# Dropping semaphore waits already made, and four PSUM banks instead of two for the output blocks, in a post-norm transformer layer

### Which function is being tuned?

```python
def attn(x):                                  # x: 4 x 2048 x 4096, 32 query heads, one K/V head
    q = (x @ Wq).reshape(b, s, 32, 128)
    k, v = split(x @ Wkv)                     # 128 columns each
    scores = einsum('bqhd,bkd->bhqk', q, k) * 128**-0.5
    scores = where(causal, scores + slopes[h] * (kpos - qpos), -inf)
    return einsum('bhqk,bkd->bqhd', softmax(scores), v).reshape(b, s, h) @ Wo

def qlora(x, wq, A, B):                       # weight tiled 4 times along the input
    return x @ tile(wq, (1, 4)).T + 0.5 * (x @ A.T @ B.T)

def ffn(x):                                   # hidden 11008, rank 2
    return qlora(silu(qlora(x, w1q, a1, b1)) * qlora(x, w3q, a3, b3), w2q, a2, b2)

x = layernorm(x + attn(x))
x = layernorm(x + ffn(x))
```

### What was edited?

Two edits. `Em.emit` remembers for each engine the highest value that it has waited for on each semaphore, and leaves out a wait for that value or a lower one. And the blocks of the output projection and of the down projection take four PSUM banks in turn (the third and fourth of ps_big, P4, P5) instead of P4 and P5.

```diff
+        self.last_wait = {}
...
+        lw = self.last_wait.setdefault(e, {})
+        waits = {k: v for k, v in waits.items() if lw.get(k, -1) < v}
+        for k, v in waits.items():
+            lw[k] = v
         self.cnt[key] += inc
         tok = (key, self.cnt[key])
         self.ops[e].append((waits, fn, key, inc))
...
-            pso = P4 if do % 2 == 0 else P5
-            pn = "P4" if do % 2 == 0 else "P5"
+            pso = [ps_big[:, 1024:1536], ps_big[:, 1536:2048], P4[:], P5[:]][do % 4]
+            pn = ["G2", "G3", "P4", "P5"][do % 4]
...
-                    mm = e.matmul(pso[:], WA[sl][:, 128 * (c % 16):128 * (c % 16) + 128],
+                    mm = e.matmul(pso, WA[sl][:, 128 * (c % 16):128 * (c % 16) + 128],
```

More of the change, by code:

```diff
@@ L644, in build_program @@
             E("dve", lambda e, do=do, pso=pso: e.tensor_tensor(
-                xprime[:, TOK * do:TOK * (do + 1)], XR[do % 2][:], pso[:], op=OP.add),
+                xprime[:, TOK * do:TOK * (do + 1)], XR[do % 2][:], pso, op=OP.add),
               reads=[pn, f"XR{do % 2}"], writes=[f"X{do}"])
@@ L776, in down_fn @@
                     sl = slots[cc // 11]
-                    e.matmul(pso[:], WA[sl][:, 128 * (cc % 11):128 * (cc % 11) + 128],
+                    e.matmul(pso, WA[sl][:, 128 * (cc % 11):128 * (cc % 11) + 128],
                              xa[:, TOK * (8 + cc):TOK * (9 + cc)], start=(cc == 0), stop=False)
-                return e.matmul(pso[:], WA[slots[0]][0:2, 1408:1536], T2[:],
+                return e.matmul(pso, WA[slots[0]][0:2, 1408:1536], T2[:],
                                 start=False, stop=True)
@@ L786, in build_program @@
                 xprime[:, TOK * do:TOK * (do + 1)], xprime[:, TOK * do:TOK * (do + 1)],
-                pso[:], op=OP.add),
+                pso, op=OP.add),
               reads=[pn, f"X{do}"], writes=[f"X{do}"])
```

### What did one profiled run look like?

One profiled execution on the slowest core, in us unless ns is written; L12 is line 12 of the kernel. 1 busy time (PEld: TensorE's weight loads), 2 busy tenths in 40 slices (PEclk: granted clock), 3 DMA queues, 4 the chain that ended last, 5 costly groups with the idle time before them and its releaser, 6 DMA issues.

```text
span 5667.0 us, 55036 instructions; the slowest of 8 cores (5623.4 to 5667.0 us)
## 1 busy us (share of the span) xinstructions
PE 3864.2 (68%) x15668; PEld 1489.6 (26%) x15668; DVE 1083.0 (19%) x2360; ACT 1020.6 (18%) x2152; POOL 683.3 (12%) x1291
## 2 busy tenths in 40 slices
PE   3586666678666666677477677777788566666683
PEld 0132222233222221222133333333433122212231
DVE  0012222310410111101322222223300401111103
ACT  0012233311200000011023333333311200000010
POOL 2100000001012222213000000000011022222220
PEclk9987777579777787789777777765599677777797
DMA  6551122047333333357521111100067133333453
GB/s 97 83 91 33 35 38 38 8 85 142 64 49 54 53 56 53 55 88 112 121 47 23 29 25 23 31 16 1 5 124 149 31 55 54 54 52 56 65 93 100
DMA packets 159067, 337.71 MB, mean 60 GB/s; under 512 B 31161, under 2 KB 39482, under 8 KB 158786
## 3 DMA queue, kind: packets, MB, share of 16 engines
q0 software_dynamic: 138736, 300.29, 32.8%
q1 hardware_dynamic: 20050, 33.90, 1.8%
HBM read 617.48 MB, written 16.78 MB: 112 GB/s over the span
## 4 chain that ended last, share of the span: by engine, by line
PE 36%; DMA 34%; issue 14%; DVE 8%; ACT 6%; POOL 1%; DVEq 1%; ACTq 0%; POOLq 0%; SPq 0%
DMA WB<-w 22%; PE P L257 10%; PE P L635 5%; DMA WA<-wo 4%; PE P L777 4%; PE P L514 4%; DVE PTS L506 4%; PE ps_big L434 3%; PE ps_big L431 3%; DMA arena_b<-x_fm 3%; ACT P_sb L452 2%; PE PT L501 2%; DMA WA<-w 2%; DMA y<-XR 2%; DMA WA<-b2d 1%
## 5 line engine op out<-in xcount | busy, mean ns | idle before, releaser
L452 ACT ACTIVATE P_sb<-ps_big,NB 128x512 bf16<-128x512 f32 (+1 forms) x640 | 412.3, 644 | 662.6 <-PE PT L501 251.5
L514 PE MATMUL P<-PTS,VT_sb 128*128 128x128 bf16 x2304 | 226.2, 262 | 336.4 <-DVE PTS L506 336.4
L431 PE MATMUL ps_big<-K_sb,arena_q 128*128 128x512 bf16 (+1 forms) x640 | 332.1, 519 | 122.7 <-ACT P_sb L452 95.9
L726 PE MATMUL ps_big<-arena_a,WB 128*128 128x512 bf16 x704 | 237.1, 498 | 172.8 <-DMA WB<-b3d 158.6
L726 PE MATMUL ps_big<-arena_b,WB 128*128 128x512 bf16 x704 | 236.0, 496 | 160.6 <-DMA WB<-b3d 147.0
L434 PE MATMUL ps_big<-KR,BL 8*128 8x512 bf16 (+1 forms) x640 | 327.5, 512 | 0.0
L715 PE MATMUL ps_big<-arena_b,WB 128*128 128x512 bf16 x704 | 231.5, 489 | 140.6 <-DMA WB<-b1d 100.8
L715 PE MATMUL ps_big<-arena_a,WB 128*128 128x512 bf16 x704 | 225.8, 479 | 136.1 <-DMA WB<-b1d 93.2
L257 PE MATMUL P<-arena_b,WA 128*128 128x512 bf16 x1024 | 294.7, 447 | 13.8 <-DVE XR L617 12.8
L257 PE MATMUL P<-arena_a,WA 128*128 128x512 bf16 x1024 | 288.0, 439 | 4.6 <-DMA WA<-wq 2.5
L506 DVE COPY PTS<-PT 128x1024 bf16<-128x1024 bf16 (+3 forms) x384 | 213.8, 557 | 336.2 <-PE PT L501 321.5
(11 more groups left out here) (120 smaller groups left out, 3754.5 us busy)
## 6 DMA issues: line engine op xcount, KB each, us to landing
WB<-w POOLq DMA_DIRECT2D x352, 256.0 KB, 3.7
WA<-wq POOLq DMA_DIRECT2D x128, 512.0 KB, 7.2
WA<-wo POOLq DMA_DIRECT2D x128, 512.0 KB, 7.9
WA<-w POOLq DMA_DIRECT2D x128, 352.0 KB, 5.5
arena_b<-x_fm POOLq DMA_DIRECT2D x64, 256.0 KB, 3.8
XR<-x_own SPq DMA_DIRECT2D x64, 256.0 KB, 7.9
y<-XR SPq DMA_DIRECT2D x64, 256.0 KB, 2.2
arena_a<-x_own POOLq DMA_DIRECT2D x32, 128.0 KB, 10.7
```

What stands on the lines that cost most here:

```text
L431: e.matmul(G(bk)[:, 0:c1 - c0], Qr(s)[:, 128 * l:128 * (l + 1)], K_sb[:, c0:c1], start=True, stop=False)
L452: lambda e, c0=c0, c1=c1, h=h, l=l, sl=sl, bk=bk, pb=pb: e.activation(pb[:, c0:c1], G(bk)[:, 0:c1 - c0], AF.Exp, bias=NB[:, 4 * h + l:4 * ...
L514: mm = e.matmul(P5[:, 128 * l:128 * (l + 1)], VT_sb[:, 128 * kt:128 * (kt + 1)], PTS[:, 128 * kt:128 * (kt + 1)], start=(kt == 0), stop=(k ...
L726: e.matmul(G(ub), WB[s3][:, 128 * jc:128 * (jc + 1)], xa[:, TOK * jc:TOK * (jc + 1)], start=(jc == 0), stop=False)
```

### What were the times without the change?

| what | value |
|---|---|
| time, median of 2 runs | 5660.79 us (5650.3 to 5671.27) |
| time of the profiled execution | 5668.54 us |
| its span, slowest core (all cores) | 5667.0 us (5623.4 to 5667.0) |
| TensorE / weight loads busy | 3864.2 us (68%) / 1489.6 us (26%) |
| VectorE / ScalarE / GpSimd busy | 19% / 18% / 12% |
| chain that ended last | PE 36%, DMA 34%, issue 14%, DVE 8%, ACT 6% |
| mean granted TensorE clock, slowest core | 0.775 of full speed |

### What happened to the run time?

Faster: a run takes 2.5% less time than it did.

The changed kernel took 5539.42 us (median of 11 runs, 5523.8 to 5568.35). The kernel before, run beside it, took 5687.16 us (median of 10 runs, 5650.3 to 5780.86). The ratio is 0.9754, with a 95% interval of 0.9723 to 0.9786: about 2.5% faster. In some executions the cores of one die have a lower granted clock and the time is one to two per cent longer; the ratios leave these out and so differ a little from the quotients of the medians. The forecast was 5648 us with a range of 5600 to 5680, 0.2% faster.

What follows compares the result with a forecast made beforehand. It held that what the change takes away bounds neither place: blocks wait for weights, and dropped waits were already met. Bank waits 3, block entries 3 and attention 7 us gave 13 off 5661, so 5648 us, range 5600 to 5680.

Steps and rivals of the forecast that it cites:

- the price of a met wait: Attention's hand-overs: a wait whose value the engine has already seen shows no more than about 0.01 us.
- 0.10 us for four waits: TensorE entering output and down-projection blocks: 0.31 against 0.21 us; one wait redundant, a quarter on 128 blocks, 3 us.
- Attention was given 7 us: Attention: some 20 hand-overs on a head's chain, 64 heads, 13 us at most, 7 counted.
- this case: Hand-over chain: a met wait costing some 0.1 us would give over 100 us in attention; faster by over 2%, chance 0.05.
- Four banks were to give 3 us of at most 6: Output and down projections: TensorE waited 2.9 and 3.0 us for VectorE to free banks; 3 us counted.
- The feed-forward was to stay: Feed-forward: waits are for DMAs (305.6 us for one weight), each for a new value, so none is dropped.
- The feared case: TensorE's clock: denser work granted 0.01 less, 26 us more, about 5685 us; slower by over 2% had chance 0.02.

### Why was the prediction wrong?

**The outcome and its main cause.** The kernel became 2.5% faster (ratio 0.9754, 0.9723 to 0.9786) where 0.2% was forecast. The cause is the dropped waits: with them alone, and the two banks as before, the ratio was 0.9762 (0.9713 to 0.9812), with the four banks alone 0.9995 (0.9952 to 1.0038). The clock is a smaller part (below). What the waits cost goes by their place, not by their number. Each wait is an instruction that its engine goes through in order. One that is met (its engine has waited for this value before) but stands behind the wait that comes last delays the next instruction by about 0.105 us on TensorE, 0.07 us on VectorE and 0.055 us on ScalarE (measured by adding 2, 4 and 8 of them). With all 17,633 waits kept, and the met ones only put first, the ratio was 0.9768 (0.9716 to 0.982): the same gain.

**The step that failed: the price of a met wait.** The prediction said that a met wait "shows no more than about 0.01 us". It compared the hand-over from VectorE's mask to ScalarE's exponential, 0.14 us with two waits, with that from VectorE's copy to TensorE's product with V, 0.14 us with one. These end on different engines. With a single wait ScalarE starts 0.09 us after VectorE (its square root in the query projection), and with two 0.14; TensorE takes 0.14 with one. The comparison took a difference between engines for the absence of a price, and neither place had a wait that the change drops: both took 0.13 us after. The right comparison is the same engine behind the same kind of work, with more and fewer waits: 0.36 us from ScalarE's square to TensorE's sum of squares before, 0.25 us after. Two terms were missing as well: the query projection of pass 1 and the norms, put at nothing, gave 11.1 and 7.9 us.

**The evidence was in the rows and was discounted.** At the start of an output block the forecast itself read 0.10 us for four waits and gave a quarter of it, 0.025 us, to the redundant one. That gap did not move at all (0.31 us in both). In the query projection, where TensorE has just waited for ScalarE, the gap in front of a block was 0.44 us with four waits and 0.31 us with two; so in the output blocks something hides the waits, most likely the matmuls still in flight, which no run tests. As a price 0.025 us was four times too low for TensorE, and as a place it was one where nothing is to be had.

**The sum, with the measured sizes.** Attention was given 7 us, from 20 hand-overs in each of 64 heads at no more than 0.01 us. It gained 43.8 us in pass 1, 1.37 us a head, which at 0.055 to 0.105 us a wait is some 13 to 25 waits a head. Counted in the program, a head of pass 1 has on average 6.2 met waits behind the last new one on TensorE, 8.2 on VectorE and 4.2 on ScalarE, at these prices 1.46 us. (In pass 2 it has 9.9, 9.6 and 6.3, 2.06 us, and 1.63 were gained, the query projections ahead included: not all of them delay the chain.) So the count of hand-overs was about right and the price six to ten times too small. The prediction named this case itself ("A faster one would need a met wait to cost some 0.1 us on the chain"), and gave it 5%.

**What was right.** Four banks were to give 3 us of at most 6: alone they gave nothing measurable, and with the whole change TensorE's waits at them went from 5.9 to 2.7 us. The feed-forward was to stay, since each of its waits for weights is for a new value: 854.6 and 854.5 us before, 853.8 and 854.9 after.

**The clock went the other way.** The feared case was a denser TensorE that is granted less. In the query projection of pass 1 the reverse happened: before, 5 of 11 blocks of 32 matmuls took 8.75 us in place of 7.07, since a part of them ran at 1.2 and not at 2.4 GHz; with the idle stretch ahead of each sum of squares 0.15 us or more shorter (1.36 us, and 1.56 at the first, against 1.51 to 1.81) none did. That is 8.4 of the 12.9 us gained there on core 3; on all cores it was 39 of 88 blocks before and none of 88 after. Over the whole span TensorE was busy for 48 us less with the same 15,668 matmuls (3864.2 and 3815.8 us on the slowest cores), so the clock carries at most a third of the 143 us between the two spans. In the attention of pass 1, which gained 43.8 us, the granted clock shows no part of it: 0.69 of full speed before, 0.68 or 0.69 after. The Trainium skill, in "TensorE: Matmul & The Clock Gate", under "What's actually happening", puts the half-rate clock down to how busy the engine has been. By that rule less idle time between blocks should keep the clock up, and here the trace agrees (39 of 88 blocks in part at the lower level, then none). But the fear was not empty: with TensorE's met waits dropped and those of the other engines kept, the clock in the attention of pass 2 fell from 0.73 and 0.72 to 0.67 and 0.68 on core 3, that stage took 16 us more than before, and the whole ratio was 0.9899 (0.9818 to 0.998). In pass 1 the same kernel was granted more than before, 0.72 against 0.69. Dropping the waits on all engines gave 0.73 and 0.74 in those stretches of pass 2. Why the one pattern of idle stretches loses the clock and the other does not stays open.

**Waits as instructions.** The Trainium skill, in "Perfetto Trace Analysis" under "Identifying Dependency Chains", says that an instruction which waits on several engines may have extra wait instructions inserted ahead of it. In this program every wait is written as an instruction of its own, and the counts agree: 55036 and 47685 differ by exactly the 7,351 waits dropped. What such an instruction costs that section does not say. The Trainium skill, in "VectorE: DVE Perf Modes" under "The DRAIN you can't avoid", reports that eight copies with a semaphore after each took no longer than with one after the last. It does not speak of a wait already met in front of an operation; for that the measurement here decides: 0.07 us each on VectorE.

### What carries over to other kernels?

In a kernel whose chain passes between engines every microsecond or less, count the waits in front of each operation, and drop those whose value the engine has already seen; where a wait must stay but is surely met, put it ahead of the one that comes last: reordering alone gave 0.9768, dropping 0.9762. Expect the gain where engines hand over small work, and none where they wait for transfers. To price such a thing from a trace, compare the same engine at the same instruction with more and fewer waits, never two engines; and look at the granted clock of each stage afterwards, since it can add to the gain or take it back.

### What did the runs show of the hardware that was not expected?

- A wait already met costs about 0.105 us on TensorE, 0.07 us on VectorE and 0.055 us on ScalarE when it stands between the last release and the instruction. On TensorE it can show also where nothing is waited for: in front of a block that follows such a hand-over, two waits gave 0.31 us from matmul to matmul and four 0.44 us. In front of the output blocks it did not show.
- Doubling is dearer than dropping is cheap. 7,343 more met waits cost 5.0% (1.0446 to 1.0551), 7,343 fewer saved 2.4%; the surplus lay mostly in the feed-forward stages (+59 and +56 us), where dropping had saved nothing.
- The blocks of 32 matmuls in the query projection ran in full at the higher clock (7.07 us) or in part at the lower one (8.75 us), and this went with the idle time ahead of them. With 1.36 us of it ahead of the sum of squares (1.56 for the first) 0 of 88 blocks were slow, with 1.51 to 1.81 us 39 of 88. With the waits reordered 7 of 88 were, each behind the one stretch of 1.65 us; with TensorE's met waits alone dropped 6 of 88, each behind a stretch of 1.71 us. The length of the stretch just ahead does not settle it for a single block: before, blocks behind 1.51 and 1.81 us were found in both groups. Nor is it the only cause: in the profiled run of the kernel with the waits dropped and two banks, two cores of one die had 13 slow blocks behind 1.31 to 1.36 us.
